# A DLRM tower kernel: the third layer's operands swapped, its result stored as one column per tile

**Profile.** How to read it: one execution, slowest core, us unless ns; L and a number is a source line. 1 busy time by engine, 2 the same in 40 slices (tenths; PEclk the granted TensorE clock), 3 DMA queues, 4 the chain that set the end, 5 groups by cost and what they waited for, 6 DMA issues and landing times.

```text
span 113.1 us, 3535 instructions
## 1 busy us (share of the span) xinstructions
PE 98.6 (87%) x1508; PEld 81.8 (72%) x1508; DVE 64.7 (57%) x170; ACT 62.2 (55%) x93; POOL 68.0 (60%) x67
## 2 busy tenths in 40 slices
PE   0059999969999999999997955999999999999992
PEld 0047888846867688888885743988988898988990
DVE  4194999949979999999980016011711171118211
ACT  4084979999999999999975002101260127111220
POOL 2777787877887788877787776777677100000000
PEclk9999999999999999999999997699999999999999
DMA  1799997863738199951111212122112100000000
GB/s 38 227 331 374 392 391 271 268 193 134 213 111 271 44 297 330 243 167 29 52 46 46 68 54 52 46 72 54 48 52 68 30 6 0 6 0 9 6 0 1
DMA packets 6366, 14.25 MB, mean 126 GB/s; under 512 B 1838, under 2 KB 2990, under 8 KB 6350
## 3 DMA queue, kind: packets, MB, share of 16 engines
q1 hardware_dynamic: 4430, 10.09, 27.0%
q0 software_dynamic: 1920, 3.94, 11.6%
HBM read 14.01 MB, written 0.00 MB: 124 GB/s over the span
## 4 chain that ended last, share of the span: by engine, by line
PE 80%; ACT 5%; DVE 4%; issue 4%; DMA 3%; SPq 0%; DVEq 0%
PE work_ps L252 20%; PE work_ps L253 18%; PE gram_ps L279 11%; PE work_ps L310 10%; PE work_ps L323 7%; PE rows_ps L265 5%; PE work_ps L305 4%; DMA hot_ids_sb<-hot_ids 3%; PE work_ps L290 2%; PE work_ps L330 2%; DVE hot L474 2%; ACT distance L381 1%; DVE gram L484 1%; ACT feat L394 1%; ACT table_hi L370 1%
## 5 line engine op out<-in xcount | busy, mean ns | idle before, releaser
L224 POOL DMA_INDIRECT rows<-tbl,ids_sb x60 | 67.2, 1120 | 19.3 <-issue 18.0
L252 PE MATMUL work_ps<-hot,table_hi 128*128 128x512 f32 x80 | 33.8, 422 | 8.0 <-DVE table_lo L464 7.0
L474 DVE TENSOR_SCALAR hot<-hot_ids_sb,row_no 128x512 fp32r<-128x512 int16 x80 | 35.2, 481 | 2.7 <-DMA hot_ids_sb<-hot_ids 2.7
L253 PE MATMUL work_ps<-hot,table_lo 128*128 128x512 f32 x80 | 32.5, 406 | 0.0
L252 PEld LDWEIGHTS work_ps<-hot,table_hi 128*128 128x128 f32 x80 | 15.8, 198 | 14.0 <-DVE table_lo L464 7.0
L464 DVE TENSOR_TENSOR table_lo<-table,table_hi 128x256 fp32r<-128x256 f32 x50 | 20.4, 417 | 4.0 <-ACT table_hi L370 3.9
L253 PEld LDWEIGHTS work_ps<-hot,table_lo 128*128 128x128 f32 x80 | 15.8, 197 | 2.9
L370 ACT CAST table_hi<-table 128x1280 fp32r<-128x1280 f32 (+2 forms) x12 | 12.9, 1079 | 6.3 <-DMA table<-tbl 6.3
L279 PE MATMUL gram_ps<-feat 128*32 128x26 f32 x1024 | 13.1, 194 | 3.1 <-issue 2.4
L506 DVE TENSOR_SCALAR h<-work_ps,b_sb 128x128 f32<-128x128 f32 x8 | 2.8, 350 | 20.9 <-PE work_ps L310 20.9
L279 PEld LDWEIGHTS gram_ps<-feat 128*32 128x32 f32 x1024 | 10.9, 109 | 5.3 <-issue 4.3
(11 more groups left out here) (33 smaller groups left out, 66.5 us busy)
## 6 DMA issues: line engine op xcount, KB each, us to landing
table<-tbl SPq DMA_DIRECT2D x6, 640.0 KB, 4.2
table<-tbl SPq DMA_DIRECT2D x4, 512.0 KB, 9.0
rows<-tbl,ids_sb POOLq DMA_INDIRECT x60, 3.2
hot_ids_sb<-hot_ids SPq DMA_DIRECT2D x1, 896.0 KB, 10.5
w1p<-w_pairs SPq DMA_DIRECT2D x1, 702.0 KB
table<-tbl SPq DMA_DIRECT2D x2, 256.0 KB, 4.3
w1d<-w_dense SPq DMA_DIRECT2D x1, 512.0 KB
w_sb<-w SPq DMA_DIRECT2D x1, 512.0 KB
```

Of the source, the lines that this page charges most:

```text
L224: nc.gpsimd.indirect_dma_start(rows[:, t, c - GATHER0, :], None, tables[f - 1], bass.IndirectOffsetOnAxis(ap=ids_sb[:, t, f - 1:f], axis=0 ...
L252: nc.tensor.matmul(hot_ps[:, q % 4, :], table_hi[:, q % HI_RING, k, :], moving, start=k == 0, stop=False)
L253: nc.tensor.matmul(hot_ps[:, q % 4, :], table_lo[:, q % LO_RING, k, :], moving, start=False, stop=k == chunks(q) - 1).then_inc(hot_used, 1)
L474: nc.vector.tensor_scalar(hot[:, n % HOT_RING, :], hot_ids_sb[:, q, :], row_no[:, counts.index(chunks(q)), k:k + 1], None, ALU.is_equal).t ...
```

**Old kernel.**

| | us |
|---|---|
| median of 3 runs | 116.78 |
| lowest and highest run | 113.8, 116.85 |
| the profiled execution, its own time | 114.95 |
| its span in the profile | 113.1 |
| TensorE matmul busy | 98.6 (87%) |
| TensorE weight load busy | 81.8 (72%) |
| VectorE busy | 64.7 (57%) |
| ScalarE busy | 62.2 (55%) |
| layer 3, 16 matmul records, mean of one | 0.271 |
| layer 3, 16 weight load records, mean of one | 0.081 |

**Reference program.**

```python
e = jnp.stack([tbl_0[ids[:, 0]], ..., tbl_25[ids[:, 25]]], axis=1)
combined = concatenate([dense[:, None, :], e], axis=1)          # 512 x 27 x 128
pairs = einsum('bfd,bgd->bfg', combined, combined)[:, iu0, iu1]  # 512 x 351
h = concatenate([dense, pairs, dense], axis=1)                   # 512 x 607
h = maximum(h @ W_top1 + b_top1, 0)                              # 512 x 512
h = maximum(h @ W_top2 + b_top2, 0)                              # 512 x 256
y = h @ W_top3                                                   # 512 x 1
```

**Change tried.** Layer 3 takes `h2` as the stationary operand and one column of `w3` as the moving one, so that a tile's 128 results lie on 128 partitions in one column. The copy takes that column, and each tile's column goes out in a transfer of its own as soon as its copy is done.

```diff
-        y_sb = sb("y_sb", [1, BATCH])
+        y_sb = sb("y_sb", [P, TILES])
...
-        y_ps = out_ps[0:1, 1, :]
+        y_ps = out_ps[:, 1, 0:1]
...
-            sp.wait_ge(y_ready, TILES)
-            sp.dma_start(out.rearrange("b o -> o b"), y_sb[:, :]).then_inc(stored, 16)
-            sp.wait_ge(stored, 16)
+            for t in range(TILES):
+                sp.wait_ge(y_ready, t + 1)
+                sp.dma_start(out[t * P:(t + 1) * P, :], y_sb[:, t:t + 1]).then_inc(stored, 16)
+            sp.wait_ge(stored, 16 * TILES)
...
-                    last = nc.tensor.matmul(y_ps, w3_sb[:, k:k + 1], h2[:, k, :],
+                    last = nc.tensor.matmul(y_ps, h2[:, k, :], w3_sb[:, k:k + 1],
                                             start=k == 0, stop=k == H2C - 1)
...
-                nc.scalar.copy(y_sb[0:1, t * P:(t + 1) * P], y_ps).then_inc(y_ready, 1)
+                nc.scalar.copy(y_sb[:, t:t + 1], y_ps).then_inc(y_ready, 1)
```

**Effect.** The edit cost 15.0% of the run time.

The changed kernel takes 132.06 us (median of 4 runs, 130.69 to 133.6), beside 115.95 us before (4 runs, 113.8 to 116.85; the table ahead of the prediction has the first three of them). The ratio is 1.150, with a 95% interval of 1.127 to 1.173: slower by about 15%. It is taken over the fast runs of each kernel alone, three and two of the four, so it isn't the quotient of the two medians. The profiled execution's span went from 113.1 to 130.4 us.

What follows compares the result with a forecast made beforehand. TensorE was taken to bound the kernel where the change acts, ending in a serial tail. Layer 3 -0.3, copy -0.1, store issue +0.2 and landing +0.3 summed to +0.1 us: 116.9 us, range 113.7 to 117.5 us.

Steps and rivals of the forecast that it cites:

- the sizing of the store: Last store at the end: 128 partitions instead of one row, issue 0.2 us more, landing up to 0.4 us more.
- up to 0.4 us more: Landing of the last store: row about 1.3 us behind its issue, ids in one piece per partition 1.7 us.
- The three earlier stores are hidden.: Column stores of the three earlier tiles: claimed hidden, with no time for them in the sum.
- The rival that the prediction named: Store's 128 four-byte writes land as slowly as a gather's 128 rows, 3.2 us, or slower: 119.3 us; slower by over 2%: 0.05.
- weight loads that no longer run ahead: Part of the slower case: loads no longer ahead of matmuls; with slow landing 2.5 us or more, 119.3 us; over 2% slower: 0.05.
- The copy: ScalarE copy in the serial tail: one element per partition instead of 128, estimated 0.16 us, 0.1 us less.
- The last layer 3: Layer 3 in the serial tail: two loads after the relu (0.24 us) and the pipeline's drain, again about 0.39 us.
- The earlier ones: Layer 3 of the three earlier tiles: load-bound at about 0.48 us instead of 0.60 us, some 0.1 us less per tile.
- The issue: Issue of the store at the end: 0.52 us over 128 partitions instead of 0.28 us for one row, 0.2 us more.

**Why the prediction failed.**

The prediction was 116.9 us, no measurable change, with a range of 113.7 to 117.5 us. The kernel took 132.06 us, 15% more than before.

**Main cause.** A tile's result leaves as 128 writes of four bytes into one stretch of 512 bytes of memory, and such neighbouring writes are very slow to finish. With the same writes sent at the same points of the program to places 4160 bytes apart, the kernel took 114.56 us; packed again in a scratch tensor, 129.62 us. Measured one at a time, such a column took 7.3 us from issue to landing, and 1.4 us with its elements 64 bytes apart.

**The step that failed** is the sizing of the store. The prediction took about 1.3 us for the landing of the row, and 1.7 us, that of the sample ids, for a transfer of one piece per partition, so "up to 0.4 us more". The last column landed 7.6 us behind its issue, where the row had taken 0.9 us: 6.7 us more at the end. The row of the ids was the wrong likeness. Those are pieces of 416 bytes read from memory and written to separate partitions; the column's pieces are written to memory side by side. The smallness of a piece alone is not the matter either: 128 pieces of four bytes, 64 bytes apart, landed in 1.4 us with their issue, as did 128 pieces of 16 bytes, packed.

The Trainium skill ("DMA: Bandwidth & Descriptors", Specifications) gives at least 512 bytes as the size for line rate, with a read-modify-write below it. The traces agree that small packed writes can be slow, but the distance decides here: four-byte writes 64 bytes apart took 1.4 us, packed ones 7.3 us.

**The second failed step** is "The three earlier stores are hidden." The prediction put them at nothing and gave no row for it. Nobody waits for them, but they cost more than the last: with all four columns sent at the end the kernel took 121.44 us, so those in midstream cost about 10.6 us. The third of them shows no cost: behind the last pairwise products, the path to the last result took 9.5 us, as before. While the first store was unfinished, the core's other transfers were slow: a gather packet took 0.48 us instead of 0.11 us, and a 16 KB packet of instructions 3.3 us instead of 1.0 us. TensorE then stood still for 3.77 us, and after the second store for 3.19 us, in the midst of 64 pairwise products between which the code has no wait. After each stop its clock was at half, 1.2 GHz, for most of the time in which it worked through four groups of layer 1, and these took 6.7 us (3.72 and 2.99) instead of 4.0 us (1.98 twice). Stops and half clock make 7.0 + 2.7 = 9.7 us of the 10.8 us by which the path from the first kept result to the last grew (39.2 us instead of 28.4 us).

That TensorE ran out of instructions is argued from the traces and not shown: the stretched instruction packets, the stops in code without waits, and that no long stop is left with columns spread out or columns at the end. Gathers don't explain the second stop, as none was under way. But the stops outlasted the instruction packets by 2.6 and 0.6 us and ended while the store's completion signals came in (87.05 to 91.56 us and 103.79 to 107.73 us), and no run held up the instructions alone. So how an unfinished store stops TensorE stays open. The Trainium skill ("Runtime: NRT & Kernel Launch", Instruction fetch mechanics) has each sequencer fetch its instructions in 16 KiB blocks through a DMA queue of its own while it executes the current ones; the 16 KB packets of the instruction queue in this trace agree. By that rule, slow DMA engines would reach TensorE without any wait in the program.

**The rival that the prediction named**, a column landing as slowly as a gather (3.2 us) for 119.3 us, had the right side and too small a size; it also counted the landing at the end alone. Its other half, weight loads that no longer run ahead, does not show in the time: with the swap and no columns stored the kernel was as before.

**What held.** The copy fell from 0.26 to 0.16 us as estimated. The last layer 3 took 0.40 us on the chain, beside 0.39 us before. The earlier ones took 0.34 us instead of 0.53 us, a gain of 0.2 us where 0.1 us was forecast. The issue grew less than forecast, from 0.28 to 0.33 us instead of 0.52 us. With the swapped operands but no columns stored, the kernel took 115.70 us (113.75 to 116.37) beside 115.78 us before; the ratio of the compared runs, 1.014 with an interval of 1.006 to 1.022, leaves open whether the swap costs a per cent. Splitting the store was harmless too: one row of 512 bytes for each tile took 115.41 us, ratio 0.996 (0.987 to 1.006).

**What to carry to other kernels.**

Cost a store by the size of its pieces and by where neighbouring pieces land: a result column of four-byte elements that is contiguous in memory should leave as a row, or at least in packed pieces of 16 bytes. A transfer that no one waits for need not be free: look at what shares its DMA engines, the gathers and the instructions of an engine with long unrolled code. When an engine stops at "issue" in code without waits, look at the instruction queue's packets and at the stores that are unfinished then.

**What the runs showed of the hardware.**

- Landing, with the issue, of columns of four-byte elements: packed 128: 7.28 us, 64: 7.78 us, 32: 3.19 us; 128 of them 16 bytes apart: 1.82 us; 64 to 4160 bytes apart: 1.40 us. Four packed columns in flight together ended with a last wait of 6.7 us, so different stretches of 512 bytes did not add up.
- A slow store hides in its own records: its 144 packets took 0.8% of the engines' time in the 9.1 us behind the first store, while gather packets rose from 12.6% to 65.2% of it.
- An idle time of 3.77 us at TensorE was followed by work at 0.50 of the clock from 90 to 94 us, in which six matmul records of layer 1 took 1.28 us instead of 0.67 us.
